# A fused linear-attention and expert layer: v rotated by DMA, statistics moved between engines, another split of the last stage

### What is the reference?

```python
def layer(x):                     # x: 16 x 256 x 128, float32
    x = x + layernorm(attention(layernorm(x)))
    return x + layernorm(moe(layernorm(x)))

def attention(x):                 # 16 heads of 8 features
    q, k, v = split(x @ W_qkv + b_qkv)
    q = elu(q * 8 ** -0.5) + 1.0001
    k = elu(k) + 1.0001
    # at each position t of a sequence, running sums over positions <= t
    #   kv[e, f] += k[e] * v[f];  ks[e] += k[e]
    #   out[f] = sum_e q[e] kv[e, f] / (sum_e q[e] ks[e] + 1e-6)
    return out @ W_out + b_out

def moe(x):                       # 8 experts, hidden 512
    shared = gelu(x @ Wfc_s + bfc_s) @ Wproj_s + bproj_s
    p, i = top_k(softmax(x @ Wr), 2); p = p / sum(p)
    return shared + sum(p[e] * (gelu(x @ Wfc[e] + bfc[e]) @ Wproj[e] + bproj[e]) for e in i)
```

### Which lines change?

v is projected with its features on partitions, and SyncE's queue copies it to seven other partition offsets by DMA. TensorE's transposes and the doubled copy of v go. k plus epsilon is kept in a bank of PSUM, and each pair of rotations is one product on VectorE. The statistics of x are taken before the steps (groups 0 to 3 on VectorE, 4 to 7 on ScalarE in step 0); those of x1 come from sums that ScalarE collects while it normalizes and squares. GpSimd takes the Z product of rotation 0 and some small routing operations. The copies of the expert weights are issued between the rotations. In the last stage ScalarE takes the roots, VectorE the reciprocals, GpSimd the residual additions, and the last group is finished on VectorE. Three blocks instead of two are scattered in halves.

```diff
@@ SyncE
+            def rotate(st):
+                sp.wait_ge(s["v_ready"], st + 1)
+                for d in range(1, E):
+                    m = d * H
+                    sp.dma_start(vr[0:P - m, d], vr[m:P, 0]).then_inc(vr_in[d // 2], 16)
+                    sp.dma_start(vr[P - m:P, d], vr[0:m, 0]).then_inc(vr_in[d // 2], 16)
...
@@ ScalarE
+            def v_rows(st, again):
...
+                a.activation(vr[:, 0], (bA if again else bH)[:], ACT.Identity, bias=bv_col).then_inc(s["v_ready"], 1)
+            def k_plus_eps(st):
+                act.wait_ge(s["k_read"], st + 1)
+                a.activation(r_qk[:, 1], r_qk[:, 1], ACT.Copy, bias=FEAT_EPS).then_inc(s["k_eps"], 1)
+            def squares_of_x1(i):
+                act.wait_ge(s["x1_ready"], i)
+                alone(act)
+                for j in range(TILES):
+                    ins = a.activation(attn[:, j], Xt(i - 1, j), ACT.Square, scale=float(D),
+                                       bias=neg_sum2[:, j:j + 1], accum_out=sq2[:, j:j + 1])
+                ins.then_inc(s["sq_done"], 1)
...
@@ TensorE
-            def v_rotated(st, d, again):
-                if again or d >= 2:
-                    pe.wait_ge(s["kv_prod"], E * st + d - 1)
-                for j in range(TILES):
-                    ins = t.transpose(bV[d % 2][:, j * P:(j + 1) * P], vdup[:, j, d * H:d * H + D], ident[:])
-                ins.then_inc(s["vt_done"], 1)
...
+                    t.matmul(bA[:], w3[:, 2 * D:3 * D], xn_t[:], start=True, stop=True).then_inc(s["v_mm"], 1)
...
@@ VectorE
-            def prod(i, d):
-                if d == 1 and from_on(i, 1):
+            def prod(i, pair):
+                if pair == 0 and from_on(i, 1):
                     dve.wait_ge(s["z1_ready"], i)
-                dve.wait_ge(s["vt_done"], E * i + d + 1)
-                v.scalar_tensor_tensor(out=KV[:, d], in0=qk0[:, 1], scalar=FEAT_EPS, in1=bV[d % 2][:],
-                                       op0=ALU.add, op1=ALU.mult).then_inc(s["kv_prod"], 1)
+                dve.wait_ge(vr_in[pair], (64 if pair else 32) * (i + 1))
+                v.tensor_tensor(KV[:, 2 * pair:2 * pair + 2], bK[:].unsqueeze(1).broadcast_to([P, 2, STEP]),
+                                vr[:, 2 * pair:2 * pair + 2], ALU.mult).then_inc(s["kv_prod"], 1)
...
-                if nxt and again:
...
-                    ln0_sums(i + 1)
...
-                if tail:
-                    dve.wait_ge(s["x1_ready"], i)
-                    sums_of(2, lambda j: Xt(i - 1, j))
-                if tail:
-                    mean_var(2, i)
...
@@ GpSimd
+                    g.tensor_tensor(Z[:, 0], KV[:, 0], qn[:], ALU.mult).then_inc(s["z0_ready"], 1)
                     g.tensor_tensor(Z[:, 1], KV[:, 1], qn[:], ALU.mult).then_inc(s["z1_ready"], 1)
...
@@ last stage: GpSimd before, ScalarE and VectorE after
-                g.tensor_tensor(rstd[:, m], ve[:, m], neg_half[:], ALU.pow).then_inc(s["fin_pow"], 1)
+                a.activation(ve[:, g % 3], mv[:, g % 3, :, 1], ACT.Sqrt, bias=ln_eps[:, 0:1]
+                             ).then_inc(s["fin_root"], 1)
+                v.reciprocal(rstd[:, m], ve[:, m]).then_inc(s["fin_own"], 1)
```

More of the change, by code:

```diff
@@ L127, in sandwich_kernel @@
         bq_scaled = sb("bq_scaled", [P, 1])
[L128 to L134, removed]
+        bkv_col = sb("bkv_col", [P, 2])
+        bk_col, bv_col = bkv_col[:, 0:1], bkv_col[:, 1:2]
+        bias_raw = sb("bias_raw", [P, 2, D])
+        bias_part = [sb(f"bias_part{n}", [P, 2, D], BF16) for n in range(3)]
+        bias3 = sb("bias3", [P, 2, D], BF16)
         b12 = sb("b12", [P, NE, CH + D])
@@ L139, in sandwich_kernel @@
         SH = sb("SH", [P, NT, D])
+        mv0 = sb("mv0", [P, NT // 2, 2])
+        sum0 = sb("sum0", [P, NT // 2])
+        sq0 = sb("sq0", [P, NT // 2])
+        ve0 = sb("ve0", [P, NT])
+        rstd0 = sb("rstd0", [P, NT])
+        neg_mean0 = sb("neg_mean0", [P, NT])
+        neg_sum0 = sb("neg_sum0", [P, NT])
+        shift0 = sb("shift0", [P, NT])
+        attn_sum = sb("attn_sum", [P, TILES])
+        neg_sum2 = sb("neg_sum2", [P, TILES])
+        sq2 = sb("sq2", [P, TILES])
         bst = sb("bst", [P, 3, TILES, 6])
@@ L271, in sandwich_kernel @@
         blk_scat = [sem(f"blk_scat{n}") for n in range(NBUF)]
+        x_in = [sem(f"x_in{n}") for n in range(2)]
+        vr_in = [sem(f"vr_in{n}") for n in range(E // 2)]
         y_in = [sem(f"y_in{n}") for n in range(NS)]
@@ L357, in _ @@
                          pads[:, NE:PADS, :, :].rearrange("p a c n -> p (a c) n")).then_inc(s["spare_in"], 16)
+            for e in range(0, NE, 2):
+                pack(e)
+                pack(e + 1)
+                rotate(2 + e // 2)
+            for st in range(2 + NE // 2, NS):
+                rotate(st)
             sp.wait_ge(s["spare_in"], 16)
@@ L413, in _, with store_half @@
                              .rearrange("(t p k) d -> p t (k d)", p=P, k=2)).then_inc(y_in[g], 16)
[L414 to L418, removed]
+            def store_half(half):
+                j = TILES * (NS - 2) + 2 * half
+                sp.wait_ge(s["fin_done"], NS - 1 + half)
                 sp.dma_start(out_rows[j * P:(j + 2) * P, :].rearrange("(t p) d -> p t d", p=P),
                              SH[:, j:j + 2]).then_inc(s["out_stored"], 16)
+            for g in range(NS - 2):
+                store(sp, g, "fin_done", g + 1)
+            store_half(0)
+            store(sp, NS - 1, "fin_last", 1)
+            store_half(1)
             sp.wait_ge(s["out_stored"], 16 * (NS + 1))
@@ L473, in _, with bias_part_done @@
                    allow_small_or_imprecise_dtypes=True).then_inc(s["consts"], 1)
+            pool.wait_ge(s["rows_in"], 32)
+            parts = [0]
+            def bias_part_done(ins):
+                parts[0] += 1
+                ins.then_inc(s["bias_parts"], 1)
+                pool.wait_ge(s["bias_parts"], parts[0])
+            bias_part_done(g.tensor_copy(bias_f, bias_raw[:]))
+            for n in range(3):
+                row = slice(32 * n, 32 * n + 1)
+                bias_part_done(g.memset(ones3[row, :], 1.0))
+                bias_part_done(g.memset(eps3[row, :], bf16_parts(DEN_EPS)[n]))
+                bias_part_done(g.tensor_copy(bias_part[n][:], bias_f))
+                bias_part_done(g.tensor_copy(bias3[row], bias_part[n][row]))
+                if n < 2:
+                    bias_part_done(g.tensor_tensor(bias_f, bias_f, bias_part[n][:], ALU.subtract))
             def fill_pads():
@@ L498, in iteration @@
                     inv_std(1, i)
-                if nxt:
-                    inv_std(0, i + 2)
                 if isinstance(i, int) and i == 0:
+                    inv_std0_early()
                     fill_pads()
+                    means_late()
+                if nxt and routed:
+                    route_gaps(i)
+                    route_chosen(i)
                 if tail:
                     pool.wait_ge(s["attn_ready"], i)
+                    sum_of_x1(i)
                     Xs = X[:, bass.ds(TILES * (i - 1), TILES), :]
                     g.tensor_tensor(Xs, Xs, attn[:], ALU.add).then_inc(s["x1_ready"], 1)
[L507 to L510, removed]
+                if nxt and routed:
+                    route_counts(i)
+                if not head:
+                    scatters(i, 0, 1)
+                if tail and not nxt:
+                    inv_std2(i)
+                if nxt:
                     pool.wait_ge(s["kv_sum"], 4 * i + 1)
@@ L515, in iteration @@
                         pool.wait_ge(s["out_done"], i)
+                    g.tensor_tensor(Z[:, 0], KV[:, 0], qn[:], ALU.mult).then_inc(s["z0_ready"], 1)
                     g.tensor_tensor(Z[:, 1], KV[:, 1], qn[:], ALU.mult).then_inc(s["z1_ready"], 1)
+                if nxt and routed:
+                    route_placed(i)
+                if tail and nxt:
+                    inv_std2(i)
+                if isinstance(i, int) and i == 1:
+                    inv_std0_late()
                 if routed:
@@ L520, in _ @@
             all_iterations(pool, iteration)
-            scatters(NS + 1, 0, 2 * TILES)
             def scatter_block(b, n, turn):
-                last = isinstance(b, int) and b >= NB - 2
+                if isinstance(b, int) and b == 2:
+                    scatters(NS + 1, 0, 2 * TILES)
+                last = isinstance(b, int) and b >= NB - HALVED
                 if last:
-                    pool.wait_ge(s["half_yr"], b - NB + 3)
+                    pool.wait_ge(s["half_yr"], b + 1 - NB + HALVED)
                 else:
@@ L538, in _, with residual @@
             over_blocks(pool, scatter_block)
[L540 to L547, removed]
-                g.tensor_tensor(rstd[:, m], ve[:, m], neg_half[:], ALU.pow).then_inc(s["fin_pow"], 1)
-                pool.wait_ge(s["fin_pow"], n + 1)
-                g.tensor_tensor(shift[:, m], neg_mean[:, m], rstd[:, m], ALU.mult).then_inc(s["fin_shift"], 1)
```

(131 more changed lines are left out.)

419 lines of the change are left out of this document (242 added, 177 removed).

### Where does the old version spend its time?

The page is one execution under the profiler, slowest core; times in us unless marked ns, Lnnn a source line. Parts: engine busy times, 40 slices in busy tenths (PEclk is TensorE's granted clock), DMA queues, the critical chain, the costliest instruction groups (busy, mean ns, idle before and its releaser), DMA issues.

```text
span 422.5 us, 9184 instructions
## 1 busy us (share of the span) xinstructions
PE 369.7 (88%) x2848; PEld 336.6 (80%) x2848; DVE 329.1 (78%) x907; ACT 240.7 (57%) x505; POOL 243.8 (58%) x318
## 2 busy tenths in 40 slices
PE   6689499889799797997977969999999999999970
PEld 3368479689598695985976969989999999997870
DVE  5899999999999999999899556866665555562292
ACT  3423354765856749468452667755666666653572
POOL 5510420585674865756637485777766666665282
PEclk9959889999999999999996989999999999999996
DMA  6999000010010000100101586999988888821953
GB/s 169 277 211 206 0 3 2 1 33 19 8 44 0 25 25 0 38 13 18 34 1 32 180 282 193 265 269 294 287 251 250 251 248 248 254 73 43 315 186 98
DMA packets 43772, 54.36 MB, mean 129 GB/s; under 512 B 4561, under 2 KB 34561, under 8 KB 43745
## 3 DMA queue, kind: packets, MB, share of 16 engines
q1 hardware_dynamic: 38906, 44.42, 37.9%
q0 software_dynamic: 4544, 9.35, 6.4%
q10 hardware_dynamic: 294, 0.26, 0.2%
HBM read 40.06 MB, written 18.15 MB: 138 GB/s over the span
## 4 chain that ended last, share of the span: by engine, by line
PE 51%; DVE 18%; ACT 12%; issue 7%; POOL 5%; DMA 4%; ACTq 1%; SPq 0%; POOLq 0%; DVEq 0%
PE bO L885 9%; PE bO L1080 8%; PE bS L1080 6%; DVE KV L1231 6%; ACT shared L570 3%; DVE KV L1225 3%; PE bV L849 3%; PE bA L868 2%; DMA expert_results<-yb,yrow 2%; PE bT L792 2%; PE bV L1057 2%; PE bV L1056 2%; PE bV L1055 2%; DVE bst L1154 2%; DVE Z L1241 2%
## 5 line engine op out<-in xcount | busy, mean ns | idle before, releaser
L533 POOL DMA_INDIRECT expert_results<-yb,yrow x78 | 83.8, 1074 | 35.7 <-issue 19.4
L491 POOL DMA_INDIRECT expert_lists<-rows,pos x64 | 78.3, 1223 | 22.0 <-issue 17.7
L1231 DVE TENSOR_TENSOR_SCAN KV<-bS,KV 128x1024 f32<-128x1024 bf16 x32 | 72.9, 2277 | 0.0
L885 PE MATMUL bO<-wout_rot,Z 128*128 128x128 f32 x512 | 63.3, 281 | 3.4 <-DVE Z L1241 2.5
L885 PEld LDWEIGHTS bO<-wout_rot,Z 128*128 128x128 f32 x512 | 61.6, 197 | 4.1 <-DVE Z L1241 2.8
L1545 DVE COPY yrow<-xb 128x2 int32<-128x2 int32 x39 | 9.4, 241 | 46.1 <-PE bO L1080 24.3
L452 POOL TENSOR_TENSOR ve<-mv,ln_eps 128x4 f32<-128x4 f32 x24 | 4.8, 200 | 69.9 <-DVE mv L1161 69.9
L1225 DVE SCALAR_TENSOR_TENSOR KV<-shared,bV 128x512 f32<-128x512 f32 x64 | 41.6, 671 | 2.0 <-PE bV L849 1.7
L849 PE MATMUL bV<-ident,shared 128*128 128x128 f32 x256 | 39.3, 290 | 3.2 <-ACT shared L608 2.6
L849 PEld LDWEIGHTS bV<-ident,shared 128*128 128x128 f32 x256 | 31.7, 152 | 6.3 <-issue 3.5
L868 PEld LDWEIGHTS bA<-w2s_sb,hs 128*128 128x128 f32 x256 | 31.8, 191 | 3.5 <-ACT hs L622 1.9
(11 more groups left out here) (318 smaller groups left out, 975.3 us busy)
## 6 DMA issues: line engine op xcount, KB each, us to landing
KV<-packed_weights SPq DMA_DIRECT2D x21, 578.0 KB, 4.7
Z<-packed_weights SPq DMA_DIRECT2D x18, 578.0 KB, 4.7
xb<-expert_lists SPq DMA_DIRECT2D x39, 129.0 KB
packed_weights<-in_L_ffn_Wfc SPq DMA_DIRECT2D x8, 256.0 KB, 9.6
packed_weights<-in_L_ffn_Wproj SPq DMA_DIRECT2D x8, 256.0 KB, 9.8
Z<-expert_results SPq DMA_DIRECT2D x4, 512.0 KB, 8.6
out<-SH SPq DMA_DIRECT2D x7, 256.0 KB, 2.3
KV<-expert_results SPq DMA_DIRECT2D x3, 512.0 KB, 6.1
```

What stands on the lines that cost most here:

```text
L491: g.indirect_dma_start(out=lists, out_offset=bass.IndirectOffsetOnAxis(ap=pos[:, m:m + 1], axis=0), in_=rows[:, m // TILES, m % TILES, :], ...
L533: g.indirect_dma_start(out=results, out_offset=bass.IndirectOffsetOnAxis(ap=yrow[n][:, c], axis=0), in_=yb[n][:, c, :], in_offset=None).th ...
L885: ins = t.matmul(bO[:, j * D:(j + 1) * D], Z[:, d, j * P:(j + 1) * P], wout_rot[:, d], start=False, stop=True, skip_group_check=True)
L1231: v.tensor_tensor_scan(w, ps_keep, w, 0.0, ALU.mult, ALU.add).then_inc(s["kv_sum"], 1)
```

### What were the times without the change?

| what | before |
|---|---|
| median of 3 runs | 425.01 us (423.76 to 427.22) |
| the profiled execution | 424.23 us, span 422.5 us |
| busy over the span | PE 88%, DVE 78%, ACT 57%, POOL 58% |
| 20 to 40 us, busy | PE 16.71, DVE 19.54, ACT 6.28, POOL 1.52 us; granted clock 0.74 |
| 115 to 140 us (loop), busy | PE 23.45, DVE 24.60, ACT 15.80, POOL 16.13 us; granted clock 1.00 |
| 290 to 370 us (expert blocks), busy | PE 80.00, DVE 48.55, ACT 49.11, POOL 55.22 us |
| transposes that rotate v, PE, line 849 | 256, 39.3 us busy |
| scans, DVE, line 1231 | 32, 72.9 us busy |

### Did it help?

The kernel now needs 2.7% less time.

The changed kernel takes 413.43 us (median of 4 runs, 412.04 to 416.11) where the kernel before takes 425.03 us: a ratio of 0.9729, with a 95% interval of 0.9664 to 0.9795. It is 11.6 us faster, but 2.4 us above the forecast range. The profiled execution has a span of 412.4 us.

A forecast was written before the change was run, and what follows sets the result against it. The prediction took VectorE and TensorE, both nearly full, to bound the attention loop, with VectorE left as the limit after the change, and TensorE to bound the expert blocks. 425 - 20 - 3 - 2 gave 400 us, range 389 to 411.

The forecast's parts named there:

- The step that failed: Attention loop: a step was put at 24.3 us, 3.4 us less, which over steps 1 to 6 is 20 us.
- Its sum for VectorE: Attention loop: statistics, a Z product, routing operations and wider products leave VectorE, which falls to about 23 us a step.
- said to stop being a limit: Attention loop: without the transposes that rotate v, near 9 us a step, TensorE would no longer be a limit.
- the squares as a delay: Attention loop: ScalarE squares x1, four at about 0.46 us, ahead of the next step's maps, so q, k, v come later.
- the 32 transposes of a step: Attention loop: the transposes that rotate v leave TensorE, about 0.275 us each, near 9 us a step.
- The rotation by DMA: Attention loop: transfers taking some 14 us instead of 7 would give about 436 us; slower by over 1% had 0.05.
- the last step and the entry: Last attention step and entry to the expert blocks: a gain of 2 to 3 us.
- the last stage: Last stage: ScalarE's pace near 1.9 us a group replaces GpSimd's about 2.1, with a shorter tail; 2 us in all.
- The granted clock of TensorE: Less work on TensorE may lower its clock, 0.74 between 20 and 40 us, and eat part of the gain.

### Why the direction was right and the size wrong

The forecast was 400 us, with 389 to 411; the kernel takes 413.43 us, from 425.03. Faster was right.

**The main cause.** The step of the attention loop is set by a ring, a chain of waits that closes on itself once a step and has only TensorE and ScalarE work in it. It is 27.7 us long before and 27.2 after. All of the 3.7 us that the change takes from VectorE in a step lies outside it. Of the ring itself the change takes 2.8 us (the rotation of v) and puts 2.3 us back (mainly the statistics of x1 on ScalarE, and a part of the output projection that TensorE had done in a wait before). Two runs show it. In the kernel before, with two of VectorE's three sets of statistics taken of one tile of four, the loop step stayed at 27.7 us, the same ring with no piece of VectorE; that kernel took 421.27 us against 423.93, a gain made outside the loop. The changed kernel with the statistics of x1 given back to VectorE had a step of 26.3 us instead of 27.3 and took 409.38 us: more work on VectorE, less time.

**The step that failed: "I put a step at 24.3 us, 3.4 us less. Over steps 1 to 6 that is 20 us."** Measured from the inversion of the denominators on VectorE in step 1 to that in step 7, the changed kernel gains 3.0 us, and in the loop 0.3 us a step. The forecast read two busy engines (VectorE 98% and TensorE 94% of 25 us) as the limits and subtracted work from them. Its sum for VectorE was nearly right, about 23 us a step forecast and 23.6 measured; what failed is that the step would follow it. TensorE, said to stop being a limit, still does 14 of the 27.2 us of the ring. VectorE was indeed a limit: with exp for the shared expert's gelu, which takes 1.4 us from the ring in the changed kernel, the kernel before stayed at 424.21 us, with steps of 27.3 us and a chain that lies on VectorE. But the ring stood 0.4 us above it. The chain of waits showed this: between two denominator matmuls, 27.7 us apart, it has no piece of VectorE. The two ends of that chain, 100.93 and 128.64 us, were quoted for the length of the step, and what lies between them was not read.

The Trainium skill, on the page "Perfetto Trace Analysis", section "Identifying the Most-Contended Engine", says that the most contended engine is the one with the highest occupancy (TensorE and DMA are judged by other measures), and to optimize it first. In this case's loop the measurement decides otherwise: VectorE had the highest occupancy, 27.3 of 27.7 us, and with 12 of its instructions gone from each step (26.4 us busy) the step did not move.

**What the change did to the ring.** It took out the rotation of v: from the v projection to the main run of the output projection the chain takes 1.34 us instead of 3.70. Four more of the rotating transposes (0.48 us) had lain right behind the denominators. In their place came the read-outs of the sums for the statistics of x1, each an instruction of its own on ScalarE (0.36 us, by the run with these statistics back on VectorE), so that this piece takes 6.24 us instead of 6.27. The change put the squares of x1 in, between the copy of x and the next projection of q: 4.65 us instead of 3.63. The output projection now runs as a whole behind the v projection, where before the first 8 of its 64 instructions ran earlier, while TensorE waited for ScalarE's copies of v: 7.59 us instead of 6.69. With the small differences of the other pieces the sum is -0.49 us. The forecast named the squares as a delay, but took the step from VectorE's load all the same. With the statistics of x1 back on VectorE the ring was 26.0 us instead of 27.2, 0.85 us of it by the squares and 0.36 by the read-outs beside the normalization, and the kernel took 4.1 us less.

**A term that was mis-sized: the 32 transposes of a step, "about 0.275 us each, near 9 us".** TensorE's busy time of a step fell by 3.25 us. 0.275 us is the length of one instruction in the profile; they overlap, and 32 in a row take 3.57 us, as the output projection's rows show. The transposes were 4.6 us busy in a step of the loop, not 9. The table of the kernel before had a price near this one: 256 of them, 39.3 us busy, are 4.9 us for each of the eight steps.

**The rotation by DMA, the stated way to a slower kernel,** did not come. In the loop VectorE waits 0.75 us a step for a rotated copy, off the ring; with v rotated only for the first group the kernel took 413.29 us, the same.

**Where the 11.6 us did come from,** in the spans, which differ by 10.1: 5.1 us by step 2, before the ring is closed, as the shared expert begins only in that step (between 40 and 65 us VectorE is busy 24.7 of 25 us before and 24.8 after, so less work on it should count; no run separates this share); 1.2 us in the loop from step 2 to step 7; 1.8 us from there to the last attention output; 1.6 us on the way through the expert blocks, of which 1.05 between two blocks, whose second layers begin 4.58 us apart before (277.23 and 281.81) and 3.53 after (268.55 and 272.08); 1.6 us in the last stage up to the last instruction of VectorE; and 1.2 us lost behind it. The forecast had nothing for the start and step 0, 2 to 3 us for the last step and the entry (3.4 came in all), and 2 us for the last stage.

**The last stage** behaved nearly as forecast. Three of ScalarE's rows in the changed kernel's timeline (start, length):

```profile
398.58 1.51 ACT L1009 ACTIVATE SH<-bO,shift,rstd 128x128 f32<-128x128 f32 x4
399.96 0.33 ACT L1000 ACTIVATE ve<-mv,ln_eps 128x4 f32<-128x4 f32 x1
400.14 1.54 ACT L1009 ACTIVATE SH<-bS,shift,rstd 128x128 f32<-128x128 f32 x4
```

The groups come 1.56 us apart where ScalarE alone paces (1.9 forecast, 2.1 before): four normalizations of 456 ns overlap and take 1.51 us, which is again less than their lengths added up. Earlier they follow TensorE's sums (1.8 us a group), and one group waited 1.08 us for a shift that took 1.28 us on VectorE instead of 0.16. The stage is 1.6 us shorter.

The granted clock of TensorE was lower early, as was held possible: 0.67 between 20 and 40 us and 0.73 between 40 and 65, with TensorE busy 15.3 of 20 and 16.9 of 25 us, against 0.74 and 0.86 with 16.7 and 18.7 us busy. What this cost no run shows. In the loop it was 1.00 in both, so it does not explain the missing gain.

### What carries over to other kernels?

Before subtracting work from the busiest engine, follow the chain of waits from one instruction to the same instruction a period later and add up its pieces: only work on that ring shortens the step, and only until the busiest engine's load is reached. Here two limits stood 0.4 us apart: in the loop of the kernel before, relieving VectorE gave nothing, shortening the ring gave 0.5 us a step, and both together gave 0.9. When work moves from a full engine to an emptier one, ask where in the emptier engine's queue it lands; 1.6 us of squares on a ScalarE with 9 us to spare cost the step 0.85 us, and the read-outs of the running sums beside the normalization 0.36, because they came ahead of what TensorE waited for. A saving counted in instruction lengths on a pipelined engine should be taken from the time of a run of them.

### What did the runs show of the hardware that was not expected?

A table load of 1.28 us costs what the queue around it makes of it: of the two in a step, leaving out the one ahead of exp shortened its piece of the ring by 1.29 us, and the one ahead of gelu by 0.17: without it the chain goes through TensorE's logits and shared-expert matmuls, which had run beside the load. The Trainium skill, on the page "ScalarE: Activation LUTs", section "What ACT_TABLE_LOAD costs", gives 1283 ns for the load, and about 2.66 us with the drain for every switch. The trace agrees on the load (mean 1283 ns). The ring lost 1.43 us for both loads together, so as a price on this ring the larger figure would be too much for either.

An operation of VectorE can stand still while GpSimd runs one. In the last stage of the changed kernel, by the timeline:

```profile
395.69 1.27 POOL L701 TENSOR_TENSOR SH<-SH,X 128x512 f32<-128x512 f32 x1 [0.48 <-ACT SH L1009]
395.69 1.28 DVE L1803 SCALAR_TENSOR_TENSOR shift<-mv,rstd 128x4 f32<-128x4 f32 x1
```

The shift of four numbers takes 0.16 us in the groups before and behind it. In the last group, beside GpSimd's sums from 401.76 us on, it takes 0.93 us, and there it lies on the chain that ended last. The same in the kernel before with fewer statistics, where GpSimd's product L516 ran from 136.54 for 1.27 us, to 137.81:

```profile
136.80 1.03 DVE L1292 TENSOR_TENSOR chosen_acc<-chosen_acc,chosen_sum 128x8 bf16<-128x8 bf16 x1
```

It takes 0.154 to 0.157 us each time in the kernel before, and here it ends when GpSimd's does. The Trainium skill, on the page "SBUF — State Buffer", section "SBUF: two separate sides", says that a VectorE operation with two SBUF inputs and a GpSimd operation that reads SBUF use one pair of ports under an exclusive lock, held for the whole instruction. In both cases here both operations have two inputs in SBUF, and the trace agrees. So work moved to GpSimd can come back as a wait on VectorE.

ScalarE's running sums are instructions of their own: the changed kernel has eight a step beside the activations they belong to, about 0.2 us each.

```profile
L776 ACT ACTIVATE shared<-X,neg_sum 128x128 f32 x8 | 3.1, 389 | 0.0
...
L730 ACT ACTIVATION_READ_ACCUMULATOR shared<-bO,shift,rstd 128x1 f32 x8 | 1.6, 205 | 0.0
...
L776 ACT ACTIVATION_READ_ACCUMULATOR shared<-X,neg_sum 128x1 f32 x8 | 1.5, 188 | 0.0
```

These are groups of two steps (97.05 to 151.51 us) on ScalarE; in the timeline the squares and their sum reads take 1.6 us of a step.

The copies of v between partitions (32 to 224 KB each) land 2.6 to 2.8 us after their issue, by the medians of the page, and are issued 0.64 us apart, so a step's 14 take 9 us to issue. In the later steps of the loop the share of the DMA engines is 0.28 to 0.33 instead of 0.06. In the step shown above it is 0.46, with copies of expert weights in it: with v rotated only for the first group it is 0.24 in that step and 0.06 in the later ones. The loop step is 27.3 us either way.
